# A lambda-layer block on one core: remainder taps in one burst, residual reloads on SyncE's queue, more output tiles through GpSimd

## The chip, the cores and the metric

One core of a Trainium2 chip runs the whole kernel. The metric is device time in microseconds, median of three executions. The profile is one further execution of the same program on the chip.

## The reference, cut to what matters

32 images of 512 channels and 64x64 pixels. Each passes group normalisation (32 groups) and then a bottleneck block whose middle is a lambda layer with 15x15 position taps.

```python
residual = x                                       # x is the normalised image
h = relu(bn(conv1x1(x, conv1_w)))                  # 512 -> 128 channels
q = bn(conv1x1(h, q_w)); k = softmax(conv1x1(h, k_w)); v = bn(conv1x1(h, v_w))
pos = position_lambdas(emb, v)                     # 15x15 convolution of v, 16 sets of taps
content = einsum('bkm,bvm->bkv', k, v)
h = einsum(q, content) + einsum(q, pos)            # 4 heads x 32 = 128 channels
h = relu(bn(h)); h = bn(conv1x1(h, conv3_w))       # 128 -> 512 channels
return x_in + relu(h + residual)
```

## The kernel before

Every engine runs its own program, and semaphores join them. One loop (31 passes) holds two halves, and a last image is written out behind it.

**The lambda half** (`lam`) works on image b in six units u = 0 to 5, three for each half of the pixels. Units 0 and 3 begin with `content` (L597, 16 matrix products that start the sums in PSUM banks of `ring[2]` and `ring[3]`). Each unit then has four steps i = 0 to 3. A step makes two weight slots of the next unit (`weights`, L498, bf16), which ScalarE or VectorE copies out of `ring[0]` and `ring[1]` (L691), and adds 16 products of the position taps (L643, fp32). The taps table holds 14 of 15 rows for one pixel row of each 8x8 block; `rest` (L607) adds the missing row as 64 very small fp32 products for each half, 22 rows deep and 16 columns wide. Before, `rest` runs in four pieces of 16, one behind each step of units 1 and 4. An fp32 product counts as two records of TensorE, a bf16 one as one; each record has its weight load beside it on the page's PEld.

Meanwhile SyncE's queue loads X (8 MB) of image b+1, VectorE takes its statistics (L863), and at the end of each half SyncE shuffles the sums S into h2 (L387, 16 transfers a half).

**The mixed half** follows a list of names, `mix_names()`. A name is a piece of work for one ring slot: c0 to c3 (L517, the first 1x1 convolution of image b+1 for a chunk of 1024 pixels), q and k (L524, L529), cl and cp (the content lambda, L545 and L549), o0.0 to o3.3 (L573, the 16 output tiles of image b, chunk and channel group), and w0.s and r0, r1 (the first weights of the next lambda half). TensorE, VectorE, ScalarE and GpSimd each walk the same list, so its order is the order on every engine. `placed` gives each name one of four ring slots in turn, and TensorE waits until the name that held the slot before has been read.

An output tile n = 4j+t needs the unnormalised X again as residual. X chunk j is therefore read a second time ("reload"). Before, ScalarE issues it right behind its relu of c_j (L776), on a queue of its own. A tile of `VEC_TILES` costs VectorE two passes (L1014 and L1017, both reading PSUM). A tile of `POOL_TILES` costs VectorE one pass (L1010) into T, one of two buffers that lie in S; then ScalarE applies relu (L730) and GpSimd adds (L1166). VectorE may start pool tile i only when GpSimd has finished pool tile i-2.

SyncE's program is one ordered queue too: in the mixed half it holds the q parts' store and reload (L349, L350, L356), v's store and reload (L363 to L374), and the 16 output stores (L395). A wait in it holds all that stands behind.

## Time and profile before

| | |
|---|---|
| median of 3 runs | 5229.73 us (5228.72 to 5236.8) |
| the profiled execution's own time | 5228.72 us |
| its span | 5227.0 us |
| TensorE matmul busy | 4672.8 us (89%), 49366 records |
| weight loads busy | 2740.0 us (52%) |
| VectorE busy | 2957.6 us (57%) |
| ScalarE busy | 2282.6 us (44%) |
| GpSimd busy | 748.4 us (14%) |
| mean granted TensorE clock | 0.926 |
| HBM | 219 GB/s over the span |

Read it as a kernel in which TensorE works nearly all the time, at a clock that is not always the full one, and in which no other engine is near its limit on average. Where the missing tenth of TensorE goes has to be read image by image.

### The profile page before, as it was taken

What the parts mean: (1) busy time and instruction counts of PE and PEld (TensorE: products, weight loads), DVE (VectorE), ACT (ScalarE), POOL (GpSimd) and SP (SyncE); (2) the same over time, 40 slices, a digit from 0 to 9 for tenths busy, and PEclk for the clock granted to TensorE, in tenths of its full rate; (3) what the DMA queues carried; (4) which work ended last, traced back from release to release, by engine and by line L of the source; (5) the groups of instructions that cost most, each with busy time, mean ns of one, the idle gap of its engine ahead of it and who ended that gap; (6) DMA issues with size and microseconds to landing.
All of it is one profiled execution on the core that took longest, in us unless ns stands there. A gap on an engine that the chain in (4) does not pass through costs nothing.

```text
span 5227.0 us, 121426 instructions
## 1 busy us (share of the span) xinstructions
PE 4672.8 (89%) x49366; PEld 2740.0 (52%) x49366; DVE 2957.6 (57%) x4695; ACT 2282.6 (44%) x2816; POOL 748.4 (14%) x433
## 2 busy tenths in 40 slices
PE   4899999899999899999899999999988999999897
PEld 2555555555455555555555555455555555555454
DVE  4465565565555565545656556556556555556553
ACT  1444444444444454444444444444444444445443
POOL 0011110111111111101111111111111111011111
PEclk8898999999999999999989998999999899989998
DMA  3678766678666787666786667876667876678765
GB/s 97 190 237 280 239 212 233 232 251 282 216 213 232 239 271 257 196 227 233 250 278 206 218 229 238 281 243 210 243 225 251 281 233 200 236 234 266 262 192 201
DMA packets 540244, 1217.09 MB, mean 233 GB/s; under 512 B 54312, under 2 KB 236588, under 8 KB 539820
## 3 DMA queue, kind: packets, MB, share of 16 engines
q1 hardware_dynamic: 474348, 950.15, 56.1%
q10 hardware_dynamic: 65472, 260.05, 14.0%
q8 instruction: 416, 6.82, 0.5%
q14 instruction: 8, 0.07, 0.0%
HBM read 777.68 MB, written 365.22 MB: 219 GB/s over the span
## 4 chain that ended last, share of the span: by engine, by line
PE 50%; issue 12%; DVE 12%; DMA 8%; SPq 7%; ACT 7%; POOL 2%; ACTq 0%; DVEq 0%; POOLq 0%
PE ring L498 13%; PE ring L643 13%; PE ring L517 9%; PE ring L573 6%; SPq L387 5%; DMA h<-S 4%; PE ring L597 4%; DMA X<-x_dram 3%; PE ring L524 2%; POOL X L1166 2%; ACT region L782 2%; PE ring L607 2%; DVE S L1010 2%; DVE ring L1014 2%; DVE region L965 2%
## 5 line engine op out<-in xcount | busy, mean ns | idle before, releaser
L691 ACT COPY region<-ring 126x1024 f32<-126x1024 f32 x1184 | 1163.2, 1015 | 1137.4 <-PE ring L498 1127.9
L573 PE MATMUL ring<-h,w3T 128*128 128x512 f32 x2048 | 1016.3, 637 | 130.7 <-DVE S L1010 82.1
L517 PE MATMUL ring<-X,w1e 128*128 128x512 f32 x2048 | 911.0, 598 | 49.7 <-DVE w1e L887 28.9
L498 PE MATMUL ring<-Qt,Ep 96*126 96x256 bf16 x5120 | 851.4, 308 | 101.3 <-ACT region L691 65.7
L643 PE MATMUL ring<-region,V 126*32 126x128 f32 x24576 | 875.2, 287 | 20.4 <-issue 20.4
L498 PEld LDWEIGHTS ring<-Qt,Ep 96*126 96x126 bf16 x5120 | 626.6, 152 | 346.9 <-issue 171.2
L643 PEld LDWEIGHTS ring<-region,V 126*32 126x32 f32 x24576 | 675.0, 115 | 240.6 <-issue 230.1
L691 DVE COPY region<-ring 126x1024 f32<-126x1024 f32 x352 | 430.1, 1222 | 630.7 <-PE ring L498 630.7
L863 DVE BATCH_NORM_STATS2 st<-X 128x6 f32<-128x512 f32 x1024 | 624.6, 677 | 207.2 <-DMA X<-x_dram 207.1
L573 PEld LDWEIGHTS ring<-h,w3T 128*128 128x128 f32 x2048 | 381.2, 199 | 570.2 <-issue 366.9
L517 PEld LDWEIGHTS ring<-X,w1e 128*128 128x128 f32 x2048 | 382.4, 190 | 527.9 <-issue 478.2
L965 DVE SCALAR_TENSOR_TENSOR region<-ring,pbi,region 64x512 f32<-64x512 f32 x256 | 179.4, 739 | 767.4 <-ACT region L782 766.3
L1166 POOL TENSOR_TENSOR X<-X,S 128x1024 f32<-128x1024 f32 x192 | 451.4, 2351 | 929.8 <-ACT S L730 929.8
L1014 DVE SCALAR_TENSOR_TENSOR ring<-X,r1cur,ring 128x1024 f32<-128x1024 f32 x320 | 410.5, 1283 | 128.1 <-PE ring L573 127.1
L1159 POOL TENSOR_TENSOR region<-region 64x1024 bf16<-64x1024 f32 x128 | 273.2, 2134 | 1331.0 <-ACT region L786 1331.0
L730 ACT ACTIVATE S<-S,bcur 128x1024 f32<-128x1024 f32 x192 | 220.2, 1147 | 540.4 <-DVE S L1010 540.4
L1017 DVE SCALAR_TENSOR_TENSOR X<-ring,bcur,X 128x1024 f32<-128x1024 f32 x320 | 411.0, 1284 | 11.4
L774 ACT ACTIVATE region<-ring,nb 128x1024 f32<-128x1024 f32 x128 | 142.0, 1109 | 574.1 <-DVE nb L894 300.9
L1152 POOL MEMSET region<- 64x224 f32 x32 | 13.0, 406 | 2209.6 <-PE ring L643 2165.7
L529 PEld LDWEIGHTS ring<-wkvT,region 128*128 128x128 f32 x2048 | 238.2, 191 | 103.9 <-issue 103.0
L710 ACT ACTIVATE h<-h,pbi,psc 128x1024 f32<-128x1024 f32 x128 | 151.2, 1229 | 272.6 <-DMA h<-S 272.6
L529 PE MATMUL ring<-wkvT,region 128*128 128x48 f32 x2048 | 254.1, 277 | 0.0
(127 smaller groups left out, 3069.5 us busy)
## 6 DMA issues: line engine op xcount, KB each, us to landing
X<-x_dram SPq DMA_DIRECT2D x132, 2048.0 KB, 21.0
out_dram<-X SPq DMA_DIRECT2D x512, 512.0 KB, 9.9
X<-x_dram ACTq DMA_DIRECT2D x124, 2048.0 KB, 9.4
Qt<-q_parts SPq DMA_DIRECT2D x768, 128.0 KB, 4.1
V<-v_windows SPq DMA_DIRECT2D x96, 1024.0 KB, 8.2
h<-S SPq DMA_DIRECT2D x1024, 64.0 KB, 2.0
q_parts<-region SPq DMA_DIRECT2D x128, 256.0 KB, 3.2
v_windows<-region SPq DMA_DIRECT2D x64, 512.0 KB, 5.8
```

The source lines that it names most:

```text
L498: last = nc.tensor.matmul(dst[0:TROWS, i * 256:(i + 1) * 256], taps(u, xo, yo), Q[:, :, xo * BLK + yo, :], start=(i % 2 == 0), stop=True, ...
L517: last = nc.tensor.matmul(dst[:, hh * HALF:(hh + 1) * HALF], w1e[:, c, :], X[:, j, c, hh * HALF:(hh + 1) * HALF], start=(c == 0), stop=(c ...
L529: last = nc.tensor.matmul(dst[:, i * KV:(i + 1) * KV], h1[:, j % 2, i * P:(i + 1) * P], wkvT[:, :], start=True, stop=True)
L573: last = nc.tensor.matmul(dst[:, yb * HALF:(yb + 1) * HALF], w3T[:, t, :], src, start=True, stop=True)
L643: last = nc.tensor.matmul(bank_of(i)[c * DV:(c + 1) * DV, (g % 4) * P:(g % 4 + 1) * P], V[0:TROWS, VSLOT[t], xb, yb * DV:(yb + 1) * DV], W ...
L691: return engine_copy(dst, src)
L863: return nc.vector.bn_stats(st[:, c, 2 * j + hh, :], X[:, j, c, hh * HALF:(hh + 1) * HALF])
L965: last = nc.vector.scalar_tensor_tensor(low[:, yb, :, :, :], psum, pbi[0:QC, 2:3], hi[:, yb, :, :, :], ALU.add, ALU.subtract)
L1014: nc.vector.scalar_tensor_tensor(src[:, :], X[:, j, t, :], r1cur[:, t:t + 1], src[:, :], ALU.mult, ALU.add).then_inc(whole_sum, 1)
L1017: nc.vector.scalar_tensor_tensor(X[:, j, t, :], src[:, :], bcur[:, t:t + 1], X[:, j, t, :], ALU.add, ALU.max).then_inc(out_ready, 1)
L1159: nc.gpsimd.tensor_tensor(q12[:, 1, cols], r1[:, j % 2, :], q12[:, 0, cols], ALU.subtract)\
L1166: nc.gpsimd.tensor_tensor(X[:, j, t, :], X[:, j, t, :], T[:, i % 2, :], ALU.add).then_inc(pool_out, 1)
```

## The change

Five edits go together.

- `rest` is no longer cut in four. All 64 products of a half stand right behind `content`, in unit 0 and unit 3, and the waits on their operands move there.
- The lists of output tiles change: VectorE's own fall from ten (0, 2, 3, 5, 7, 8, 10, 12, 13, 15) to six (1, 4, 7, 10, 13, 15); GpSimd's rise from six to ten.
- In the list of names, q3 and k3 move behind o1.1, cl behind o2.1, cp behind o2.2.
- The residual's reload leaves ScalarE. SyncE issues it (`refill`) and waits for c_j's last product first.
- SyncE's output stores are spread: tiles 0 to 7 now stand between the q and v transfers instead of 0 to 3.

```diff
-VEC_TILES = [0, 2, 3, 5, 7, 8, 10, 12, 13, 15]
+VEC_TILES = [1, 4, 7, 10, 13, 15]
...
-    order = ["c0", "nb", "c1", "q0", "k0", "o0.0", "o0.1", "c2", "q1", "k1", "o0.2", "o0.3", "c3", "q2", "k2", "q3", "k3",
-             "o1.0", "o1.1", "o1.2", "o1.3", "cl", "o2.0", "cp", "o2.1", "o2.2", "o2.3"]
+    order = ["c0", "nb", "c1", "q0", "k0", "o0.0", "o0.1", "c2", "q1", "k1", "o0.2", "o0.3", "c3", "q2", "k2",
+             "o1.0", "o1.1", "q3", "k3", "o1.2", "o1.3", "o2.0", "o2.1", "cl", "o2.2", "cp", "o2.3"]
...
+            def refill(b, j):
+                sp.wait_ge(c_full, (b + 1) * NCH + j + 1)
+                reload(b, j)
...
                 lam(b, False)
+                refill(b, 0)
+                refill(b, 1)
                 store_q(b + 1, 0)
+                store_out(b, 0)
                 load_q(b + 1, 0)
-                store_out(b, 0)
                 store_out(b, 1)
+                refill(b, 2)
                 store_q(b + 1, 1)
+                store_out(b, 2)
                 load_q(b + 1, 1)
-                store_out(b, 2)
+                store_out(b, 3)
+                refill(b, 3)
                 store_q(b + 1, 2)
-                store_out(b, 3)
+                store_out(b, 4)
                 load_q(b + 1, 2)
+                store_out(b, 5)
                 store_q(b + 1, 3)
                 store_v(b + 1)
                 load_q(b + 1, 3)
+                store_out(b, 6)
+                store_out(b, 7)
                 load_v(b + 1)
-                for n in range(4, 16):
+                for n in range(8, 16):
                     store_out(b, n)
...
-            def rest(half, i):
-                for g in range(4 * i, 4 * i + 4):
+            def rest(half):
+                for g in range(16):
...
                                 pe.wait_ge(clp_ready, b + 1)
+                                pe.wait_ge(vrem_in, b * 16 + 16)
+                                pe.wait_ge(rem_by_act, b + 1)
+                                pe.wait_ge(rem_by_dve, b + 1)
...
                                 content(HALF_OF[u])
-                            if u == 1:
-                                pe.wait_ge(vrem_in, b * 16 + 16)
-                                pe.wait_ge(rem_by_act, b + 1)
-                                pe.wait_ge(rem_by_dve, b + 1)
+                                rest(HALF_OF[u])
...
-                        if u % 3 == 1:
-                            rest(HALF_OF[u], i)
...
-                    if with_reload:
-                        act.dma_start(X[:, j, :, :], xv[im - 1, :, :, j * CHUNK:(j + 1) * CHUNK]).then_inc(res_in[j], 16)
```

How the instructions stand, in three places. Line numbers of the changed kernel are 8 to 12 higher behind the first edits. First TensorE at the start of a loop pass, unit 0: content (L597), then the taps (L643) and weights (L498) of the steps. Before:

```order
L498 MATMUL ring<-Qt,Ep 126x256 x8
L622 ISA
L623 ISA
L597 MATMUL ring<-Qt,CLp 32x512 x16
L635 ISA
L638 ISA
L639 ISA
L643 MATMUL ring<-region,V 32x128 x16
L482 REGISTER_ALU
L498 MATMUL ring<-Qt,Ep 126x256 x4
L482 REGISTER_ALU
```

After (content is L609, rest L619, taps L655, weights L510):

```order
L510 MATMUL ring<-Qt,Ep 126x256 x8
L634 ISA
L635 ISA
L637 ISA
L609 MATMUL ring<-Qt,CLp 32x512 x16
L619 MATMUL ring<-Qt 32x16 x64
L650 ISA
L651 ISA
L655 MATMUL ring<-region,V 32x128 x16
L494 REGISTER_ALU
L510 MATMUL ring<-Qt,Ep 126x256 x4
```

The 64 products of `rest` are one row now; before they stand behind the taps of unit 1, 16 at a time.

Second VectorE in the mixed half, from the last softmax step of k2 on. Before, q3's low part (L965) and k3's copies follow at once:

```order
L951 TENSOR_TENSOR kS<-kS,kst 128x128
L957 REGISTER_ALU
L965 SCALAR_TENSOR_TENSOR region<-ring,pbi,region 64x64x8 x2
L972 COPY kS<-ring 128x128
L849 REGISTER_ALU
L973 TENSOR_TENSOR region<-ring,vbias 128x256
L977 TENSOR_REDUCE kst<-kS 128x8
L849 REGISTER_ALU
```

After, tile 4 (two passes, L1022 and L1025) and tile 5 (one pass, L1018) stand ahead of q3 (L973) and k3:

```order
L959 TENSOR_TENSOR kS<-kS,kst 128x128
L1009 REGISTER_ALU
L1022 SCALAR_TENSOR_TENSOR ring<-X,r1cur,ring 128x1024
L1024 REGISTER_ALU
L1025 SCALAR_TENSOR_TENSOR X<-ring,bcur,X 128x1024
L1009 REGISTER_ALU
L1015 REGISTER_ALU
L1018 SCALAR_TENSOR_TENSOR S<-X,rcur,ring 128x1024
L965 REGISTER_ALU
L973 SCALAR_TENSOR_TENSOR region<-ring,pbi,region 64x64x8 x2
```

Third SyncE behind the second shuffle (L387), down to the second q store. Before:

```order
L387 DMA h<-S 32x512 x16
L347 ISA
L349 DMA q_parts<-region 64x1024
L350 DMA q_parts<-region 64x2x1024
L353 ISA
L356 DMA Qt<-q_parts 16x4x1024 x6
L394 ISA
L395 ISA
L395 DMA out_dram<-X 128x1024
L392 ISA
L395 ISA
L395 DMA out_dram<-X 128x1024
```

After, with the reloads (L344) and the first output store ahead of the q reload:

```order
L387 DMA h<-S 32x512 x16
L398 ISA
L344 ISA
L344 DMA X<-x_dram 128x4x1024
L398 REGISTER_ALU
L344 ISA
L344 DMA X<-x_dram 128x4x1024
L349 DMA q_parts<-region 64x1024
L350 DMA q_parts<-region 64x2x1024
L392 ISA
L395 DMA out_dram<-X 128x1024
L353 ISA
```

The two reloads of 2 MB stand ahead of the first q store on the same queue.

## Rows read from the trace of the kernel before

**Rows 1.** Answer for line 749 (first scalar work of each image): durations, first and last start.
```profile
L749 ACT ACT_TABLE_LOAD  x31: 1283/1283/1283, 152.3 to 4939.6; - x31
```

**Rows 2.** Windows: stretch, its us, busy us of PE, PEld, DVE, ACT, POOL, PEclk, DMA share, GB/s.
```profile
955.05:993.62 38.57, 36.05 (x626) 26.43 (x626) 19.89 (x30) 19.95 (x23) 0.00 (x0) 0.78 0.87 317
...
1115.80:1149.93 34.13, 30.41 (x625) 21.94 (x625) 19.88 (x30) 19.88 (x23) 0.00 (x0) 0.95 0.95 349
...
1149.93:1176.13 26.20, 25.09 (x589) 18.22 (x589) 15.79 (x39) 11.74 (x14) 0.58 (x3) 1.00 0.18 43
```

**Rows 3.** Timeline, TensorE, fast image: start us, us, line, operation, count, [idle before].
```profile
1115.80 3.84 PE L597 MATMUL ring<-Qt,CLp 96*32 96x512 bf16 x16
...
1128.76 0.44 PE L607 MATMUL ring<-Qt 22*32 22x16 f32 x32
...
1131.16 0.36 PE L607 MATMUL ring<-Qt 22*32 22x16 f32 x18
...
1133.16 0.31 PE L607 MATMUL ring<-Qt 22*32 22x16 f32 x14 [1.64 <-issue]
...
1139.49 0.44 PE L607 MATMUL ring<-Qt 22*32 22x16 f32 x32 [1.60 <-issue]
```

**Rows 4.** Timeline, TensorE, slow image, same stretch of the program.
```profile
972.81 0.40 PE L607 MATMUL ring<-Qt 22*32 22x16 f32 x14 [2.05 <-issue]
...
975.04 1.94 PE L643 MATMUL ring<-region,V 126*32 126x128 f32 x32
```

**Rows 5.** Timeline, TensorE, fast image, second half.
```profile
1162.89 0.44 PE L607 MATMUL ring<-Qt 22*32 22x16 f32 x32
...
1165.29 0.44 PE L607 MATMUL ring<-Qt 22*32 22x16 f32 x32
```

**Rows 6.** Page, part 3: queue, kind: packets, MB, share of 16 engines.
```profile
q8 instruction: 416, 6.82, 0.5%
```

**Rows 7.** The same part, DMA queues, for the stretch 1130.6 to 1131.5 us.
```profile
q8 instruction: 1, 0.02, 7.7%
```

**Rows 8.** Timeline, TensorE, output stage and next image's front.
```profile
1038.83 4.12 PE L573 MATMUL ring<-h,w3T 128*128 128x512 f32 x8 [0.37 <-ACT h L710]
...
1043.62 7.13 PE L517 MATMUL ring<-X,w1e 128*128 128x512 f32 x16 [0.67 <-DVE region L965]
...
1095.03 3.58 PE L573 MATMUL ring<-h,w3T 128*128 128x512 f32 x4 [2.95 <-DVE S L1010]
...
1098.40 0.75 PE L498 MATMUL ring<-Qt,Ep 96*126 96x256 bf16 x4
```

**Rows 9.** Timeline, ScalarE and SyncE: a reload, the shuffle, the first use of h2.
```profile
1021.32 10.11 SPq L387 DMA_DIRECT2D h<-S  x16
...
1028.18 0.38 ACTq L776 DMA_DIRECT2D X<-x_dram  x1
...
1037.54 1.24 ACT L710 ACTIVATE h<-h,pbi,psc 128x1024 f32<-128x1024 f32 x1 [8.38 <-DMA h<-S]
```

**Rows 10.** Page, part 6: issues, KB each, median us from issue to landing.
```profile
X<-x_dram ACTq DMA_DIRECT2D x124, 2048.0 KB, 9.4
...
h<-S SPq DMA_DIRECT2D x1024, 64.0 KB, 2.0
```

**Rows 11.** Timeline, VectorE: first and last step of its unbroken stretch.
```profile
1068.14 1.40 DVE L965 SCALAR_TENSOR_TENSOR region<-ring,pbi,region 64x512 f32<-64x512 f32 x2 [4.08 <-ACT region L782]
...
1093.71 1.27 DVE L1010 SCALAR_TENSOR_TENSOR S<-X,rcur,ring 128x1024 f32<-128x1024 f32 x1
```

**Rows 12.** Groups by line and shape: count, busy us, mean ns, idle before.
```profile
L1166 POOL TENSOR_TENSOR X<-X,S 128x1024 f32<-128x1024 f32 x192 | 451.4, 2351 | 929.8 <-ACT S L730 929.8
...
L1017 DVE SCALAR_TENSOR_TENSOR X<-ring,bcur,X 128x1024 f32<-128x1024 f32 x320 | 411.0, 1284 | 11.4
```

**Rows 13.** Answer for line 951: durations ns min/median/max.
```profile
L951 DVE TENSOR_TENSOR kS<-kS,kst x128: 291/1668/1675, 110.8 to 5064.9; 128x128 f32<-128x128 f32 x128
```

**Rows 14.** Timeline, SyncE: issues of the last q reload (six transfers).
```profile
1089.93 4.98 SPq L356 DMA_DIRECT2D Qt<-q_parts  x6
```

More of the change, by code:

```diff
@@ L763, in lam, with front @@
                         sums(b, 1, 2)
-            def front(name, at, im, with_reload):
+            def front(name, at, im):
                 kind, j = name[0], int(name[1])
@@ L809, in _ @@
                 elif name[0] in "cqk" and name[1] in "0123":
-                    front(name, AT_PRO, 0, False)
+                    front(name, AT_PRO, 0)
             with nc.Fori(0, B - 1, engines=OrderedEngineSet([act.engine]), hint_back_edge=True) as b:
@@ L817, in _ @@
                     elif name[0] in "cqk" and name[1] in "0123":
-                        front(name, AT_MIX, b + 1, True)
+                        front(name, AT_MIX, b + 1)
                     for n in late:
```

## The prediction, made before the changed kernel had run

> **What bounds the kernel now.** I read four views: the distance from one image to the next, the windows of two images, the timeline of TensorE inside them, and the timelines of the other engines where TensorE waits.
>
> The first scalar operation of a lambda half comes 31 times, from 152.3 to 4939.6 us [rows 1]: 4787.3 / 30 = 159.6 us for an image. Images are not alike. From `content` of unit 0 to `content` of unit 3 one takes 34.13 us at a granted clock of 0.95, another 38.57 us at 0.78 [rows 2]. All else being near equal (a period of 155.9 and 160.7 us for these two), the mean of 159.6 means about three slow images in four, so this stretch is 37.5 us on average. The second half of the units takes 26.20 us at full clock and is free of stalls [rows 2].
>
> Inside the fast image TensorE runs dry twice, at L607, for 1.64 and 1.60 us, and both times the view says "issue": it waited for no semaphore [rows 3]. The two places lie one block of program apart. From the 19th record of the second burst to the first of the fourth there are 14 + 32 records of L607, 64 of L643, 16 of L498, each with its weight load, and four register operations: 256 instructions. The instruction queue moved 6.82 MB in 416 packets for 98,732 matmuls and weight loads [rows 6], 237 for each packet, and one such packet starts in the 0.9 us around the first stall [rows 7]. So I read the stalls as waits for program code. In the slow image the same place costs 2.05 us and the taps behind it take 1.94 us for 32 records instead of about 1 us: half clock, 1.2 instead of 2.4 GHz [rows 4]. One stall and the half clock cost 38.57 - 34.13 = 4.4 us more than two stalls.
>
> How fast code comes: in the fast image the two stalls end at 1133.16 and 1139.49 us [rows 3], so a block of 256 instructions took 6.3 us there, with the DMA engines 95% busy. In the second half they are 18% busy [rows 2], and the same mix of L643, L607 and L498 (144 instructions in 2.40 us, the distance of two bursts [rows 5]) shows no stall: 256 instructions in 4.3 us are delivered.
>
> In the mixed half VectorE works from 1068.14 to 1094.98 us without a pause [rows 11], and the tiles that it frees decide when o3.0 may start (2.95 us of waiting) and w0.0 behind it, at 1098.40 [rows 8].
>
> **The change part by part, per image.** I take the profiled execution (5228.72 us, 1 us under the median) as base.
>
> *`rest` in one burst, unit 0.* The stretch without its two stalls is 34.13 - 3.24 = 30.9 us. A piece of 32 records takes 0.44 us at most [rows 3], 14 ns each, where the code is there; behind a stall 14 records took 0.31 us [rows 3], 22 ns each. The burst's 128 records take 1.8 us by the first and 2.8 by the second; I take 2.2, near the first since content (3.84 us for 16 products) gives time to prepare, against 1.8 in four pieces: +0.4. The stall: 256 instructions of the burst and the taps behind it are used up in about 3.0 us, and the block takes 6.3 us under X's loads, which run there as before: 3.3 us, and I add 0.1 for its tail: 3.4. Bounds 0 (the code is already there) and 5.0 (stalls of both kinds in one image). Low clock: burst and stall are over 5 us in which TensorE streams little; before, 2.05 us of idle time were enough for 4.4 + 1.2 = 5.6 us of loss in a region that went on with L607. Now the steps behind it hold only L643 and L498, as in the second half, which runs at 1.00 [rows 2]; I take under half of it, 2.6 us (bounds 0 and 5.6). Sum 30.9 + 0.4 + 3.4 + 2.6 = 37.3, against 37.5: -0.2.
>
> *`rest` in unit 3.* Before, 0 us of stall. Now the same burst, +0.4. With a block in 4.3 us or less and 3.0 us of use: 1.3 us of stall (bounds 0 and 3.3). That the clock falls here has half a chance, and costs a third of the 5.6 us if so, 1.9: +1.0. Sum +2.7.
>
> The Trainium skill, "Runtime: NRT & Kernel Launch", Instruction fetch mechanics, says that instructions come in 16 KiB blocks of 256 while the current ones run, and that crossing a block is mostly hidden. By that rule neither burst stalls, which is the second case below; the 1.64, 1.60 and 2.05 us [rows 3, 4] speak against it for dense tiny products, and the stall-free second half [rows 5] for it.
>
> The waits that move to unit 0 cost nothing: the copies of r0 and r1 are what the second weight slot waits for anyway, and the rest of v is issued behind the last q reload, about 1097, some 20 us ahead of content at 1115.80 [rows 3, 14].
>
> *Reload on SyncE's queue.* Before, the reload of chunk 0 goes out at 1028.18, in the middle of the second shuffle, and ScalarE waits 8.38 us for h2, until 1037.54 [rows 9]. A shuffle transfer takes 2.0 us in the median [rows 10], and the 16 issues end at 1031.4 [rows 9], so alone the last would land near 1033. Now the reload stands behind it. TensorE then saves its waits of 0.37 and 0.67 us [rows 8] and everything up to k2 is 1.0 to 1.3 us earlier. X chunk 0 (9.4 us to land [rows 10]) is there near 1041, where VectorE wants it: no cost. The later reloads, 2 MB each, stand ahead of q stores on one queue; reloads 0 to 2 have slack of over 10 us, reload 3 stands ahead of q store 2 and gives back nothing or 1 us.
>
> *Tiles and order.* Between the start of q2's pass and o3.0 VectorE handled tiles 5, 7, 8, 10 twice and now 4, 7, 10: one pass of 1.28 us less [rows 12]. Against it, ScalarE does tile 3's relu ahead of q2 (0.4 us later start), and GpSimd's addition for tile 5, 2.35 us [rows 12], falls on k3's softmax. L951, with both inputs in SBUF, takes 0.29 us alone and 1.67 us in most of its 128 runs [rows 13], held until GpSimd's operation ends; L978 has the same form and will now be held about 1.1 us. Net: 1.1 (earlier) - 0.4 + 1.3 - 1.1 = 0.9 us earlier at o3.0. w0.0 also needs the last q reload, whose six issues begin at 1089.93 and take 4.98 us [rows 14], landing about 2 us later, near 1097; that path does not get shorter, so w0.0 comes 0.6 to 1.2 us earlier than 1098.40. I take 0.9. Bounds: 1.5 earlier (the low clock behind the 2.95 us wait goes too) and 2.5 later (the queue, third case). ScalarE's four relus more and GpSimd's four additions more (4 x 2.35 = 9.4 us [rows 12]) lie in their idle time. Spread stores cost nothing; they bring X of the next image earlier, which VectorE's statistics do not need.
>
> *Sum.* -0.2 + 2.7 - 0.9 = +1.6 us an image, times 31 = +50 us. The last image: its lambda half +2.5; its output tiles end with VectorE, whose passes fall from 26 to 22, 5 us, of which TensorE's own 16 tiles leave some 3.5: -1. Together +49: 5228.7 + 49 = 5278 us.
>
> **The rivals.**
> 1. *The code is there in time (faster).* Content runs 3.84 us with 32 instructions, so the next blocks could be loaded ahead. Then unit 0 to 2 takes 30.9 + 0.4 and some low clock (0.9), 32.2 instead of 37.5; the second half +0.4; the mixed half -0.9: -5.8 an image, 5228.7 - 180 = 5049 us. With stalls of half the size in both units (1.7 and 0.7) and the low clock as forecast at half its cost (1.3 and 0.5), it is -3.2 + 1.6 - 0.9 = -2.5: 5151 us. For it: the second half and its missing stalls. Against it: two stalls where 144 instructions take 2.40 us, and the burst runs at twice that rate.
> 2. *The queue (slower still).* One queue works in order; 2 MB in front of q store 2 hold it some 5 us, q reload 2 follows, and all behind it. The slack is the 1.2 us between the last q landing and w0.0. If 3.5 us pass through to w0.0, it adds 3.5 x 31 = 108 us: 5386 us. It decides from the point where the last q reload is issued after 1091. Against it: the reloads have a share of the engines today as well.
> 3. *It cancels.* Unit 0 gives 1.8 us more than I take, through fewer slow images; 5229 us.
>
> **How the numbers follow.** Forecast 0.46 (its own range 5230 to 5345), rival 1 0.30 (5050 to 5218), rival 2 0.16, rival 3 0.08 (within 0.2% of 5229.7, what a measurement of this kernel can tell from no change). Of the forecast's 0.46, 0.02 lies within 0.2% and 0.01 below it. Faster 0.31, same 0.10, slower 0.59. Range: 5120 leaves out the lower half of rival 1's cases (0.10), 5355 most of rival 2 (0.10).
>
> **What would show it.** Behind each burst an idle time of TensorE put down to "issue": 3 us in unit 0, 1 to 1.5 us in unit 3, none at the taps of units 1 and 4. Low clock behind unit 0's burst, for 3 to 7 us, and unit 2 at full clock. ScalarE's first L710 near 13 us after the first L517 instead of 17.7. L978 with a maximum over 1 us. w0.0 about 78 us after the first L517. Wrong: units 0 to 2 at 33 us or less (rival 1), w0.0 waiting for q_parts (rival 2), units 3 to 5 over 31 us.

## The result, and the profile after

The changed kernel takes 5390.03 us, the median of 4 runs (5383.96 to 5400.19), against 5230.27 for the kernel before beside it: a ratio of 1.0305, 95% interval [1.0286, 1.0323]. The forecast was 5278 us with a range up to 5355. The sign was right, the size was a third of the measured one, and the missing part lies in the mixed half, where the forecast had expected a gain. The profiled execution has a span of 5396.0 us. Lines of the changed kernel: content L609, rest L619, taps L655, weights L510, output products L585, VectorE's output passes L1018, L1022 and L1025, and on SyncE reload L344, q store L349, q load L356, output store L395.

Parts 1, 2 (two rows) and 6 of its page:

```profile
PE 4680.3 (87%) x49366; PEld 2721.4 (50%) x49366; DVE 2873.9 (53%) x4567; ACT 2431.7 (45%) x2944; POOL 1047.7 (19%) x561
...
PEclk8898899988998898998899998899998899998998
DMA  3668766678666677666786666876667766678666
...
X<-x_dram SPq DMA_DIRECT2D x256, 2048.0 KB, 11.9
h<-S SPq DMA_DIRECT2D x1024, 64.0 KB, 2.0
```

Work moved as written: VectorE 84 us less, GpSimd 299 more. TensorE is busy for nearly as long as before, so the 169 us by which the span grew are almost all idle time. Its waits by releaser (us in total, times, longest):

```profile
PE ring L510 <- issue: 156.1, 63, 4.5
PE ring L585 <- DVE S L1018: 119.0, 31, 3.9
PE ring L510 <- DMA Qt<-q_parts: 108.6, 32, 7.6
```

The same releasers in the kernel before:

```profile
PE ring L573 <- DVE S L1010: 82.1, 31, 3.0
PE ring L607 <- issue: 71.7, 40, 2.3
PE ring L643 <- issue: 20.4, 11, 4.2
PE ring L498 <- DMA Qt<-q_parts: 9.9, 2, 8.0
```

"Issue" was 92 us at rest and taps and 4.7 at the weights. The weights, w0.0, now wait for the last q reload in every image.

I cut each image by its landmarks in TensorE's timeline, for images 1 to 29 (means in us; in brackets the low-clock time in it). "To w0.0" runs from the first product of c0. The rows of some experiments stand here too, each is told below.

| kernel | units 0-2 | units 3-5 to c0 | c0 to w0.0 | w0.0 to content | image | median, us |
|---|---|---|---|---|---|---|
| before | 37.50 (12.0) | 26.19 (0.0) | 78.44 (3.5) | 17.35 (6.1) | 159.49 | 5230 |
| changed | 37.05 (10.2) | 28.25 (1.2) | 81.07 (7.1) | 18.80 (10.1) | 165.18 | 5390 |
| changed, rest back | 37.38 (11.0) | 26.19 (0.0) | 80.88 (6.1) | 18.38 (8.4) | 162.84 | 5321 |
| changed, stores back | 37.39 (10.0) | 28.69 (2.7) | 78.35 (5.6) | 17.87 (7.1) | 162.31 | 5310 |
| before, burst only | 37.53 (10.7) | 28.76 (2.5) | 78.45 (3.8) | 17.72 (7.2) | 162.46 | 5317 |
| before, stores only | 37.27 (9.2) | 26.19 (0.0) | 84.42 (6.3) | 18.53 (8.0) | 166.40 | 5443 |
| before, reload 0 only | 37.78 (12.6) | 26.20 (0.0) | 76.70 (3.2) | 17.38 (6.0) | 158.07 | 5174 |
| before, four reloads | 37.78 (11.8) | 26.20 (0.0) | 78.77 (5.7) | 18.15 (7.6) | 160.89 | 5252 |

The forecast had -0.2, +2.7, -0.9 and nothing for these four columns. Measured: -0.45, +2.06, +2.63 and +1.45. The two lambda columns are near the forecast as sums. The other two are the miss: +4.1 us an image together, where -0.9 stood.

**The lambda half.** TensorE in unit 0 of one image: start us, us, line, operation, count, [idle before]:

```profile
1806.62 3.84 PE L609 MATMUL ring<-Qt,CLp 96*32 96x512 bf16 x16
1810.39 1.26 PE L619 MATMUL ring<-Qt 22*32 22x16 f32 x128
1811.62 1.08 PE L655 MATMUL ring<-region,V 126*32 126x128 f32 x32
1816.55 1.97 PE L510 MATMUL ring<-Qt,Ep 96*126 96x256 bf16 x8 [3.85 <-issue]
```

and in unit 3:

```profile
1679.10 3.84 PE L609 MATMUL ring<-Qt,CLp 96*32 96x512 bf16 x16
1682.87 1.41 PE L619 MATMUL ring<-Qt 22*32 22x16 f32 x128
...
1686.48 0.93 PE L510 MATMUL ring<-Qt,Ep 96*126 96x256 bf16 x7 [0.95 <-issue]
```

The burst, and behind it the wait for code: 3.85 us here (mean 3.8, 3.5 to 4.5 in all 29 images; forecast 3.4), 0.95 in unit 3 (mean 1.05, 0.65 to 1.69; forecast 1.3). In unit 0 it ends 1.3 to 1.6 us after the second 16 KB packet of the instruction queue behind content has come, in every one of the 29 images, which ties it to program code. The windows of such stretches; the last three numbers are the granted clock, the DMA share and GB/s:

```profile
1642.44:1679.10 36.66, 32.33 (x625) 22.69 (x625) 19.89 (x30) 19.84 (x23) 0.00 (x0) 0.86 0.82 294
1679.10:1706.71 27.61, 25.28 (x589) 18.06 (x589) 15.80 (x39) 11.75 (x14) 0.55 (x3) 1.00 0.17 41
```

They answer to [rows 2]: 36.7 us between before's 34.13 and 38.57, and 27.6 against 26.20.

**The mixed half.** ScalarE's relu of h2 comes 13.0 us after c0's first product, as forecast, and q store 2 is issued 1.6 us earlier than before (51.4 against 53.0 us after c0). At the half's end TensorE reads (against [rows 8]):

```profile
1781.40 2.55 PE L585 MATMUL ring<-h,w3T 128*128 128x512 f32 x4 [3.89 <-DVE S L1018]
1787.89 1.11 PE L510 MATMUL ring<-Qt,Ep 96*126 96x256 bf16 x4 [3.93 <-DMA Qt<-q_parts]
1788.79 3.62 PE L585 MATMUL ring<-h,w3T 128*128 128x512 f32 x4
```

o3.0 starts 74.7 us after c0, 0.9 earlier than before, which is the forecast's number (by terms that were off, see below). But w0.0 then waits 3.93 us for the last q reload, and o3.1 behind it takes 3.62 us for four products where the next took 1.88: the granted clock is 0.50 in the first stretch and 1.00 in the second. SyncE in the same image:

```profile
1756.38 0.35 SPq L395 DMA_DIRECT2D out_dram<-X  x1
1757.12 0.41 SPq L344 DMA_DIRECT2D X<-x_dram  x1
1758.01 0.50 SPq L349 DMA_DIRECT2D q_parts<-region  x1
1758.56 0.65 SPq L350 DMA_DIRECT2D q_parts<-region  x1
1760.68 0.35 SPq L395 DMA_DIRECT2D out_dram<-X  x1
1767.71 3.79 SPq L356 DMA_DIRECT2D Qt<-q_parts  x6
1771.76 0.36 SPq L395 DMA_DIRECT2D out_dram<-X  x1
1772.18 1.31 SPq L349 DMA_DIRECT2D q_parts<-region  x1
```

q store 2 (1758.01) lies behind reload 3 (1757.12) and its last part lands at 1767.69, 9.7 us after the first was issued; before, with the reload on ScalarE's queue, that took 5.3 (1072.86 to 1078.13); the means of 29 images are 9.4 and 5.4. Output store 4 (1760.68) waits 1.5 us for its tile, store 5 (1771.76) stands in front of q store 3. Relative to c0, q load 2 is issued at 60.9 us on average (before 58.4), q load 3 at 73.7 (70.4), and the last landing comes at 80.8 (77.7). Which of these entries on the queue costs what, the page can't say; that is what the experiments are for.

### The profile page after: what moved, and what is told of

It is laid out like the page before. It is cut to its first block, busy times and chain, and to the rows that moved or that the text cites. A ratio compares the mean times of both kernels' runs of the same rounds, so it can differ in the third digit from the quotient of the medians.

```text
span 5396.0 us, 121678 instructions
## 1 busy us (share of the span) xinstructions
PE 4680.3 (87%) x49366; PEld 2721.4 (50%) x49366; DVE 2873.9 (53%) x4567; ACT 2431.7 (45%) x2944; POOL 1047.7 (19%) x561
## 4 chain that ended last, share of the span: by engine, by line
PE 63%; SPq 11%; DMA 8%; issue 7%; DVE 6%; ACT 3%; POOL 1%; ACTq 0%; POOLq 0%; DVEq 0%
PE ring L529 16%; PE ring L510 15%; PE ring L655 12%; PE ring L585 7%; DMA q_parts<-region 6%; SPq L356 5%; PE ring L609 4%; PE ring L536 3%; PE ring L541 2%; SPq L363 2%; ACT region L701 2%; DMA Qt<-q_parts 2%; DVE region L701 2%; PE ring L619 2%; SPq L366 1%
## 5 line engine op out<-in xcount | busy, mean ns | idle before, releaser
L585 PE MATMUL ring<-h,w3T 128*128 128x512 f32 x2048 | 1047.9, 653 | 141.9 <-DVE S L1018 119.0
L510 PE MATMUL ring<-Qt,Ep 96*126 96x256 bf16 x5120 | 871.5, 309 | 341.2 <-issue 156.1
L1174 POOL TENSOR_TENSOR X<-X,S 128x1024 f32<-128x1024 f32 x320 | 750.7, 2351 | 1147.3 <-ACT S L740 1147.3
L510 PEld LDWEIGHTS ring<-Qt,Ep 96*126 96x126 bf16 x5120 | 622.3, 152 | 659.0 <-issue 483.6
L655 PE MATMUL ring<-region,V 126*32 126x128 f32 x24576 | 857.4, 283 | 18.0 <-DVE region L701 9.9
L655 PEld LDWEIGHTS ring<-region,V 126*32 126x32 f32 x24576 | 654.6, 113 | 143.5 <-issue 117.9
L585 PEld LDWEIGHTS ring<-h,w3T 128*128 128x128 f32 x2048 | 396.9, 207 | 547.8 <-issue 365.1
L740 ACT ACTIVATE S<-S,bcur 128x1024 f32<-128x1024 f32 x320 | 366.7, 1146 | 538.6 <-DVE S L1018 534.2
L973 DVE SCALAR_TENSOR_TENSOR region<-ring,pbi,region 64x512 f32<-64x512 f32 x256 | 179.4, 739 | 787.6 <-ACT region L790 566.8
L1018 DVE SCALAR_TENSOR_TENSOR S<-X,rcur,ring 128x1024 f32<-128x1024 f32 x320 | 405.6, 1275 | 121.7 <-PE ring L585 119.1
L1022 DVE SCALAR_TENSOR_TENSOR ring<-X,r1cur,ring 128x1024 f32<-128x1024 f32 x192 | 246.7, 1285 | 206.8 <-PE ring L585 202.4
L609 PE MATMUL ring<-Qt,CLp 96*32 96x512 bf16 x1024 | 245.8, 1092 | 7.2 <-DMA Qt<-v_rest 7.2
```

The costliest lines, as they stand in the source:

```text
L510: last = nc.tensor.matmul(dst[0:TROWS, i * 256:(i + 1) * 256], taps(u, xo, yo), Q[:, :, xo * BLK + yo, :], start=(i % 2 == 0), stop=True, ...
L585: last = nc.tensor.matmul(dst[:, yb * HALF:(yb + 1) * HALF], w3T[:, t, :], src, start=True, stop=True)
L609: nc.tensor.matmul(bank_of(k)[c * DV:(c + 1) * DV, :], CLp[:, :], Qg[:, :, c, half * 32:half * 32 + 32, 4 * k:4 * k + 4] .rearrange("p h n ...
L655: last = nc.tensor.matmul(bank_of(i)[c * DV:(c + 1) * DV, (g % 4) * P:(g % 4 + 1) * P], V[0:TROWS, VSLOT[t], xb, yb * DV:(yb + 1) * DV], W ...
L740: nc.scalar.activation(T[:, i % 2, :], T[:, i % 2, :], ACT.Relu, bias=bcur[:, n % CT:n % CT + 1]).then_inc(half_relu, 1)
L1018: nc.vector.scalar_tensor_tensor(T[:, i % 2, :], X[:, j, t, :], rcur[:, t:t + 1], src[:, :], ALU.mult, ALU.add).then_inc(half_sum, 1)
```

## The experiments

Each kernel was timed beside the kernel before, whose median lay between 5230 and 5239 us in those rounds; the ratio is to the one beside it, with its 95% interval. "Landing" is that of the last q reload, and times like it and w0.0 are means of images 1 to 29, in us after c0.

**First four: undo one edit of the changed kernel.** One kernel puts `rest` back into four pieces in units 1 and 4, one gives the reloads back to ScalarE, one has the tile lists of before, one the order of names of before. The diffs are the lines of the change shown above, reversed.

> The changed kernel with the remainder taps back in four pieces behind units 1 and 4, all else as changed. By phases the changed kernel is 0.3 us faster in units 0 to 2 and 1.9 us slower in units 3 to 5. Theory that these sums are the burst's whole effect: 1.6 us an image come back, about 5340 us (5325 to 5355). Theory that the stall and the low clock in unit 0 only moved, and that the mixed half is untouched by it: the same. If the burst also helps the mixed half (through the clock's phase), it comes out under 5325; if the pieces in unit 1 cost more now than in the kernel before, above 5360.

Measured: 5321.36, ratio to before 1.0163 [1.0143, 1.0183]. 2.3 us an image come back, 2.1 of them in units 3 to 5; 4 us under the expected range.

> The changed kernel with the four residual reloads issued by ScalarE behind its relu, as before; SyncE's order of stores stays changed. Theory queue: q store 2 stands behind 2 MB of reload 3 on one queue (issued 1758.0, landed 1767.7 us, against 5.3 us before), so the last q reload lands 3.6 us later and w0.0 waits 3.9 us for it. Without it the last q reload lands 3 to 4 us earlier, w0.0 comes when VectorE allows; against that the h shuffle shares its time with reload 0 again (1.0 to 1.3 us lost): net -2.5 to -3.5 us an image, 5280 to 5315 us. Theory order: q3's split is 3.2 us later because tiles 4 and 5 stand ahead of q3, and this holds the last q reload by itself: w0.0 gains under 1 us and loses 1, so 5375 to 5400 us.

Measured: 5359.30, 1.0218 [1.0181, 1.0254]; last landing 79.4, w0.0 at 80.0. Neither theory. Giving the reloads back takes 1.5 us off the landing's delay of 3.1 us, but that is a net sum: reload 0 goes back too, and with it the late h2 (relu at 17.8 us, q store 2 at 53.3 instead of 51.4).

> The changed kernel with the list of VectorE's tiles of before (ten of them), all else as changed. Theory queue: the last q reload sets w0.0, VectorE's passes only what comes before; tile 5 is VectorE's again, so GpSimd's split of q3 starts at once (about 1.5 us earlier) but SyncE is held by q store 2: within 0.3% of 5390, or 1 us an image slower where VectorE's extra passes now end after the last q reload (up to 5425). Theory tiles (GpSimd's additions hold k3's softmax and the split, and delay all): 1 to 2 us an image faster, 5330 to 5360 us.

Measured: 5359.83, 1.0233 [1.0214, 1.0253]; last landing 79.8, w0.0 at 80.0, o3.0 at 73.5 instead of 74.7. That is theory tiles' time: in this kernel the new tile lists make o3.0 1.2 us later, not earlier, and cost some 30 us.

> The changed kernel with the list of names of before (q3 and k3 ahead of the second chunk's tiles), all else as changed. Theory queue: q3's split is done 3 us earlier, but q store 3 stands behind q reload 2, which stands behind reload 3: under 0.7 us an image, 5370 to 5395 us. Theory order: the last q reload lands 3 us earlier, 5300 to 5335 us.

Measured: 5412.72, 1.0333 [1.0316, 1.0351]. o3.0 comes at 72.8 instead of 74.7, yet w0.0 stays at 81.2, with the last landing at 80.9. That is the plainest evidence for what bounds the half: VectorE gives back 2 us and nothing comes of it. The medians put this kernel 23 us above the changed one, above both theories; the two intervals (1.0316 to 1.0351 and 1.0286 to 1.0323) overlap, and the profiled images don't show the difference (165.15 and 165.18 us). In all four w0.0 follows the landing by 0.2 to 0.7 us on average.

**The output stores.** They were costed at nothing in the forecast. SyncE's list in the changed kernel, put back, reloads kept:

```diff
                 refill(b, 1)
                 store_q(b + 1, 0)
-                store_out(b, 0)
                 load_q(b + 1, 0)
+                store_out(b, 0)
                 store_out(b, 1)
...
                 store_q(b + 1, 2)
-                store_out(b, 4)
+                store_out(b, 3)
                 load_q(b + 1, 2)
-                store_out(b, 5)
                 store_q(b + 1, 3)
```

> The changed kernel with SyncE's output stores placed as before (1 to 4 of them between the q transfers, 12 behind the loads of v), the four reloads still on SyncE's queue. Theory A (the reloads in front of the q stores carry the delay of the last q reload; the stores' new places don't): last q reload lands near 80.5 us after the first L529 instead of 80.8, w0.0 near 81, time 5380 to 5395. Theory B (the output stores stand between the q transfers and hold them, by their waits and their 512 KB each; the changed kernel with only the reloads moved back kept 1.7 us of the 3.1 us of delay): landing near 79.1, w0.0 near 79.4, so 1.7 x 31 = 53 us less, 5335 to 5345.

Measured: 5310.12, 1.0149 [1.0132, 1.0166]; landing 77.7, w0.0 78.4. That is 80 us less than the changed kernel: theory B's direction, and 25 us under its range. The reverse, the kernel before with only the spread stores:

> The kernel before with only the output stores spread on SyncE's queue as in the changed kernel (stores 0 to 7 between the q transfers and the loads of v); the reloads stay with ScalarE. Theory A (store 0 stands ahead of q load 0, store 4 ahead of q load 2, and each waits for its tile; the spread stores are the mixed half's loss): q load 2 issued 1.5 to 2.5 us later than 58.4, the last q reload lands 1.5 to 3 us later than 77.7, w0.0 the same, 5229 + 31 x 2.3 = 5280 to 5320. Theory B (the stores hold only together with the reloads in front of them): within 15 us of the kernel before.

Measured: 5443.06, 1.0408 [1.0385, 1.0432], 210 us slower, more than the whole change and over twice the most that was expected (5320). SyncE there, from q store 2 on:

```profile
1600.07 0.49 SPq L349 DMA_DIRECT2D q_parts<-region  x1
1600.61 0.63 SPq L350 DMA_DIRECT2D q_parts<-region  x1
1610.89 0.35 SPq L395 DMA_DIRECT2D out_dram<-X  x1
1611.28 3.86 SPq L356 DMA_DIRECT2D Qt<-q_parts  x6
```

and its waits:

```profile
SPq L395 <- POOL X L1170: 377.9, 84, 9.4
```

Output store 4 holds the queue until 1610.89, 9.4 us, for a tile that GpSimd adds late, and only then goes q load 2, whose data had landed at 1605.06, 6.2 us before. In the kernel before this row reads

```profile
SPq L395 <- POOL X L1166: 72.2, 62, 4.7
```

With the names of before, tile 4 is made behind q3 and k3, and with the tile lists of before GpSimd has it: q load 2 goes at 64.3 us after c0. In the changed kernel with one of the two put back it goes at 60.8 (names) or 59.7 (tiles). So each of those edits alone spares the spread stores the worst; together they don't remove their cost.

**The reloads.** The kernel before, with the reload of chunk 0 alone moved behind the second shuffle (the diff shown), and with all four moved:

```diff
                 lam(b, False)
+                refill(b, 0)
                 store_q(b + 1, 0)
...
-                    if with_reload:
+                    if with_reload and j:
```

> The kernel before with only the reload of X chunk 0 moved to SyncE's queue, behind the second shuffle; chunks 1 to 3 stay with ScalarE. Theory A (the shuffle's data come 4.7 us earlier, and the passes up to k2 about 1 us earlier, while nothing stands ahead of the later q stores): first L720-line relu at 13 us instead of 17.7, q stores 1 us earlier, w0.0 0.5 to 1.0 us earlier, 5200 to 5215. Theory B (w0.0 follows the last q reload, which follows the splits of q3 on VectorE, and these don't start earlier): within 5 us of the kernel before.

Measured: 5173.81, 0.9884 [0.9868, 0.9901]: 59 us faster than before. The last q reload lands at 76.2 and w0.0 comes at 76.7, 1.7 us earlier, more than the 0.5 to 1.0 expected. SyncE's waits for q store's data fall (L356, 363.9 us against 390.2 before).

> The kernel before with all four reloads on SyncE's queue, reload 3 ahead of q store 2, output stores where they were. Theory A (a reload ahead of a q store costs no time of its own, since c3's pass is over long before q2's split): as with reload 0 alone, last q reload at 76.2, w0.0 at 76.7, 5165 to 5185. Theory B (the 2 MB ahead of q store 2 make that transfer and q load 2 later: in the changed kernel with the stores back the last landing was 77.7, 1.5 us later than with reload 0 alone): landing near 77.5, 5200 to 5225.

Measured: 5251.73, 1.0033 [1.0019, 1.0048]; landing 78.5, w0.0 at 78.8. Neither theory: 27 us above B's range. Moving chunks 1 to 3 as well turns 59 us of gain into 19 of loss. Which of the three costs it was not run one by one; the traces show q load 1 going out 1.2 us later and q load 2 2.4 us later. q store 2 goes at the same 51.1 us in both, q load 2 at 56.9 in the one and 59.2 in the other. SyncE's waits for the q stores' data:

```profile
SPq L356 <- DMA q_parts<-region: 363.9, 97, 5.3
```

with chunk 0 alone, and with all four

```profile
SPq L356 <- DMA q_parts<-region: 476.3, 97, 6.9
```

The Trainium skill, "DMA: Bandwidth & Descriptors", Queues, rings and completion order, says that each issuing engine has its own row of rings, consumed in order, and that a DMA engine takes turns between rows. This agrees with the rows here: q store 2 lands 5.7 us after its issue on average with reload 3 on the other row, and 8.1 us with the 2 MB in front of it on its own row, all else in these two kernels the same but reloads 1 and 2.

**Both at once.** The changed kernel with SyncE's whole list of before and so the reloads on ScalarE, and the one with stores back and reload 3 behind q load 2:

> The changed kernel with SyncE's whole order of before and the reloads issued by ScalarE again; the burst, the tile table and the pass order stay as changed. Theory A (the queue's order is the whole of the mixed half's loss): last q reload lands near 77.7, w0.0 near 78.2 as before, and with what is left, the burst (2.3 us an image), 5229 + 70 = 5300 to 5320. Theory B (with fewer VectorE tiles and another order the splits of q come later, whatever the queue does): landing 79 or later, 5335 or more.

Measured: 5362.45, 1.0245 [1.0228, 1.0262]: theory A missed. The landing is at 77.8 as it expected, but w0.0 comes at 79.8, since o3.0 is now the later one (76.7, against 75.6 in the kernel before). With the late h2 of before, the new tile lists and order cost 45 us over the burst alone.

> The changed kernel with the output stores placed as before and the reload of chunk 3 behind q load 2 instead of ahead of q store 2 (with the stores back alone it is 5310 us, q load 2 at 59.0, last landing 77.7, w0.0 78.4). Theory A (the 2 MB of reload 3 hold q store 2, as in the kernel before with four reloads, where they cost w0.0 2.1 us): q load 2 at 56.8 to 57.5, last landing 76 to 76.8, w0.0 near 76.8, 5250 to 5275. Theory B (q3's split, which the changed kernel's order puts later, sets q store 3 at 62.8 whatever the queue does): landing 77.5 to 77.8, w0.0 78.2 to 78.5, within 10 us of 5310.

Measured: 5300.16, 1.0123 [1.0096, 1.0151]: theory B's time, but not its reason. q load 2 goes at 55.3 us, earlier than in any kernel so far, q store 3 at 61.1; but q store 3 then lands 9.0 us after its issue, against 3.9 with reload 0 alone, and the last landing is at 77.3. The 2 MB stand in front of another q transfer.

**The burst.**

> The kernel before with only rest in one burst behind content (units 0 and 3). Theory A (its costs add up with the others: -2.3 us an image was measured when it alone was undone in the changed kernel): units 0 to 2 near 37.0, units 3 to 5 near 28.2, 5295 to 5305. Theory B (part of its cost is hidden by, or caused by, the other edits, as the low clock of the leads is): within 15 us of the kernel before, or more than 100 above it.

Measured: 5317.44, 1.0156 [1.0128, 1.0183], 85 us: 12 us over theory A, units 3 to 5 at 28.76. Added to the kernel before, the burst costs 3.0 us an image; taken from the changed one it gave 2.3.

**Why code is late.** The forecast read the stall as a code block delayed by X's loads. The changed kernel, with only a quarter of the next image's X loaded (it leaves out 6 of 8 MB):

```diff
-                sp.dma_start(X[:, j, :, :], xv[im, :, :, j * CHUNK:(j + 1) * CHUNK]).then_inc(x_in[j], 16)
+                sp.dma_start(X[:, j, 0:tiles, :], xv[im, :, 0:tiles, j * CHUNK:(j + 1) * CHUNK]).then_inc(x_in[j], 16)
```

> The changed kernel with only one of the four channel tiles of each X chunk loaded for the next image (it leaves out three quarters of that load, 6 of 8 MB moved in the lambda half; reloads for the residual are whole). Theory A (the burst's stall in unit 0 is code arriving slowly under X's loads): idle time of TensorE in units 0 to 2 falls from 4.4 to about 2.5 us as in units 3 to 5 with 2.4, low clock falls from 10.2 to 3 us or less, the stretch from 37.05 to 30 to 33 us, 5200 to 5290 (the mixed half's transfers change little, as X is in by then). Theory B (the stall has nothing to do with the transfers): the stretch stays within 1 us of 37.05, over 5350.

Measured: 5383.26, 1.0293 [1.0272, 1.0315]; 36.75 us and 10.4 of low clock in units 0 to 2: theory B's numbers. The stall behind the burst fell from 3.8 to 3.1 us on average (1.9 to 4.3). But the DMA engines' share was still 1.0 until 6 us behind content, where the queue works off the output stores first, and under 0.3 only from 10 us on. The run had not unloaded the place that it was to test. So three quarters of the stores of tiles 8 to 15 were left out as well:

> The changed kernel with a quarter of each X chunk loaded for the next image, and only a quarter of output tiles 8 to 15 stored (it leaves out 6 MB of loads and 3 MB of stores an image); so the DMA engines are empty when unit 0 begins, which they weren't with X's loads alone cut (there the share was 1.0 until 6 us behind content, and the stall 2.6 to 4 us). Theory A (code blocks come slowly when the DMA engines are full): the second and third code packets start under 5 us apart instead of 6.3 to 7.1, the stall behind the burst is 0 to 1.5 us, units 0 to 2 take 30 to 33 us with under 4 us of low clock. Theory B (the code behind the loop's jump comes late by itself): packets 7 us apart as now, a stall of 3.5 us or more, units 0 to 2 over 36 us.

Measured: 5302.22, 1.0126 [1.0095, 1.0158]; units 0 to 2 at 33.76 us with 6.3 of low clock. Its window from content to the end of the stall:

```profile
1445.68:1452.99 7.31, 6.06 (x177) 2.38 (x176) 1.23 (x1) 0.20 (x1) 0.00 (x0) 0.73 0.50 196
```

the same window of the changed kernel:

```profile
1806.62:1816.55 9.93, 6.08 (x177) 2.38 (x176) 1.23 (x1) 0.12 (x1) 0.00 (x0) 0.67 1.03 403
```

and TensorE in the former:

```profile
1449.45 1.26 PE L620 MATMUL ring<-Qt 22*32 22x16 f32 x128
1450.66 1.08 PE L656 MATMUL ring<-region,V 126*32 126x128 f32 x32
1452.99 1.97 PE L511 MATMUL ring<-Qt,Ep 96*126 96x256 bf16 x8 [1.25 <-issue]
```

The same program, the same place, 1.25 us instead of 3.85 (0.95 to 1.75 in 27 of 29 images, none in two), at a DMA share of 0.50 over the window instead of 1.03. The first three code packets start at -0.1, 4.9 and 8.5 us from content's start (medians), against 0.4, 7.5 and 13.7, and the stall again ends 1.2 to 1.6 us after the second has come. So two thirds of the stall are traffic. Leaving out three quarters of X's loads alone took 0.7 us off it; a kernel with only the stores cut was not run, so that the stores carry the rest is inferred. The last 1.2 us, about what unit 3 shows, are there without that traffic, and their cause stays open. Theory A's 30 to 33 us and 4 us of low clock are missed, by 0.8 and 2.3 us.

**Can `rest` be cheaper than before?** On the kernel before with reload 0 moved, eight pieces behind the steps of units 0 and 1 (3 and 4), and eleven behind those of all three:

```diff
-            def rest(half, i):
-                for g in range(4 * i, 4 * i + 4):
+            def rest(half, k):
+                for g in range(2 * k, 2 * k + 2):
...
-                        if u % 3 == 1:
-                            rest(HALF_OF[u], i)
+                        if u % 3 < 2:
+                            rest(HALF_OF[u], 4 * (u % 3) + i)
```

> The kernel before with the reload of chunk 0 on SyncE's queue (5174 us) and rest in eight pieces of 16 products each, behind the steps of units 0 and 1 (3 and 4), in place of four pieces in unit 1 (4). Theory A (the stalls come where TensorE uses instructions faster than the code blocks arrive; thinner pieces lower the peak from 144 in 2.4 us to about 112 in 2.2): the stretch of units 0 to 2 falls from 37.8 to 34 to 36.5 us, with less issue idle time and less low clock, 5060 to 5135. Theory B (the block under X's loads is late anyway, since even steps without rest use 80 instructions in 2 us, about as fast as 256 in 6.3): 37 to 38 us, 5160 to 5185.

Measured: 5117.44, 0.9774 [0.9751, 0.9797], the fastest kernel of this study: 113 us below before, 273 below the changed kernel. Two of its stretches of units 0 to 2:

```profile
1254.67:1290.47 35.80, 31.89 (x625) 22.50 (x624) 20.22 (x30) 20.57 (x23) 0.00 (x0) 0.95 0.93 341
1411.69:1445.37 33.68, 31.89 (x627) 22.51 (x626) 20.23 (x30) 20.70 (x23) 0.00 (x0) 0.95 1.00 363
```

The mean is 35.22 us with 5.7 of low clock, against 37.78 and 12.6 without the spread. What went is mostly the half clock, not the idle time (2.7 us against 3.2). Units 3 to 5 pay 0.3 us for it (26.54 against 26.20).

> The kernel before with reload 0 on SyncE's queue and rest in eleven pieces of six products behind the steps of units 0 to 2 (3 to 5). Theory A (thinner still, fewer stalls): units 0 to 2 at 33 to 35 us instead of 35.2, low clock 2 to 5 instead of 5.7, 5060 to 5110. Theory B (what is left of stalls comes from the steps' own code, 80 instructions in 2 us, and unit 2 now has stalls too): 35 to 36.5 us, 5110 to 5160.

Measured: 5136.72, 0.9828 [0.9804, 0.9853]; 36.05 us: theory B. Eleven pieces, thinner than eight, bring nothing more.

> The kernel before with reload 0 on SyncE's queue and rest in eight pieces (5117 us), and output stores 0 to 3 moved behind the loads of v, so that no output store stands ahead of a q transfer. Theory A (each store ahead of a q transfer costs it its 512 KB and its wait): q loads 0.5 to 1.5 us earlier, last landing 75 to 76 instead of 76.5, w0.0 75.5 to 76.5, 5075 to 5105. Theory B (the last landing follows the splits of q3, which don't move; and the outputs pile up behind w0.0, beside the leads): landing 76.3 to 76.6, w0.0 the same, leads slower, 5115 to 5150.

Measured: 5214.01, 0.9961 [0.9946, 0.9975], 97 us slower than with the four early stores. Neither theory: the last q reload lands at 73.5, 3 us earlier, and w0.0 comes only 0.6 earlier (76.3), since o3.0 (73.9) bounds it then. And units 0 to 2 take 39.44 us. TensorE there, and VectorE beside it:

```profile
1453.88 1.11 PE L499 MATMUL ring<-Qt,Ep 96*126 96x256 bf16 x4 [3.20 <-DVE region L691]
```

```profile
1449.05 3.66 DVE L863 BATCH_NORM_STATS2 st<-X 128x6 f32<-128x512 f32 x6 [9.42 <-DMA X<-x_dram]
1452.62 1.21 DVE L691 COPY region<-ring 126x1024 f32<-126x1024 f32 x1
```

All 16 stores are issued late, so the next image's X comes late; VectorE waits 9.42 us for it, does its statistics in one piece and lets TensorE wait for a copy of weights that stands behind them: 3.3 us an image in units 0 to 2, against 0.8 with the four early stores.

## Why the prediction was wrong, point by point

1. **Spread stores, "cost nothing": wrong, and the largest part of the miss.** Put back, they give 80 us of the 160. A store on the queue that carries q costs its wait for the tile, and its 512 KB stand ahead of the q transfer. The forecast asked what GpSimd and ScalarE had free, but for the edit on SyncE it didn't name what was queued behind each waiting store. The row that should have warned it is SyncE's wait on GpSimd's tiles, shown above, 72.2 us in the kernel before, with a single store of a GpSimd tile ahead of the last q transfers.
2. **Reload 3 "gives back nothing or 1 us": wrong.** Alone on the kernel before, reloads 1 to 3 cost 78 us (5251.73 against 5173.81), 2.5 us an image. The forecast did put the last landing near 1097, 1.4 us ahead of w0.0 [rows 8, 14] (0.75 on average, as measured), but took the path to it as fixed. The second case, the queue, named the place and the sign (w0.0 waits for q_parts), had 0.16, and came with 3.5 us to w0.0; measured are 2.6. Its sum of 5386 us is 4 us from the 5390 measured, and that is luck: it priced the 2 MB alone and left out the stores, which carry 80 us, and the leads.
3. **h2 earlier: right, and too small.** The relu is at 13.0 us. With it alone o3.0 comes 1.9 us earlier (73.7 instead of 75.6). On the kernel before the edit is worth 59 us, 1.9 us an image (1.4 in the table, 1.7 at w0.0), against the 1.0 to 1.3 in the text.
4. **Tiles and order: the 0.9 us at o3.0 is right by luck.** The forecast added 1.1 for h2 and -0.2 for tiles and order (-0.4 + 1.3 - 1.1). Measured are 1.9 for h2 alone, and with tiles and order (and the burst) on the kernel before, reloads and stores where they were, o3.0 comes 1.1 us later (76.7 against 75.6): one of VectorE's passes less did not make up for what the new lists and order hold up. Two errors of about 0.8 us cancelled, and w0.0 hung on something else. What tiles and order are worth together depends on the queue: 45 us of loss with the reloads on ScalarE. With the reloads on SyncE it was not measured alone; 5251.73 plus the burst's 69 to 85 us would be 5321 to 5337, against the 5310.12 measured, so a small gain there is inferred, not shown. In the changed kernel the tile lists alone cost 30 us.
5. **Unit 0: right as a sum, by terms that were off.** The burst takes 1.3 us, not 2.2 (the forecast carried the 14 and 22 ns a record of short pieces over to 128 records); the stall 3.8, not 3.4. -0.45 against -0.2.
6. **Unit 3: the steps were right, the sizes off.** Stall 1.05 against 1.3, the burst 0.3 us shorter than the four pieces where +0.4 stood, about 0.7 us through low clock against 1.0, and 0.3 us of waiting for a copy of weights that was not in the sum: +2.06 against +2.7. The measured cost of the whole edit, 69 to 85 us, is what -0.2 + 2.7 gave, 78.
7. **The leads: no term.** They cost 1.45 us an image, with 4.0 us more at low clock. With the stores back, and w0.0's wait for the q reload nearly gone with them, it is 0.5 and 1.0 us. That the wait costs clock behind it fits this and the 0.50 read at o3.1; no run changed the wait alone.

Terms in 31 images: 4.1 us x 31 = 127 us from points 1, 2 and 7, where the forecast had -28.

## What to carry to other kernels

Before moving a transfer in an ordered queue, write down for each entry what it waits for and which later entry feeds the engine that ends the stage; an entry with a wait delays all behind it, and one without still puts its bytes ahead of them. Moving one transfer can pay where moving four does not: reload 0 behind the shuffle that it had disturbed gained 59 us, reloads 1 to 3 ahead of q stores lost 78. Both the early and the late placement of the output stores were slower here than the one between. And a dense run of tiny products cost waiting for code and low clock, so try spreading it thin before gathering it.

## What the runs showed of the hardware

- 128 records of 16 columns ran in 1.26 to 1.43 us in the changed kernel, 10 to 11 ns each; a piece of 32 took 0.44 us [rows 3], 14 ns each, and a piece of 16, in the last kernel above, 0.31 us. An estimate from these three: 8 to 10 ns a record and 0.15 to 0.2 us more for a piece as a whole.
- The second code block behind content started 7.1 us after the first at a DMA share of 1.0, and 5.0 us after it at 0.50 over the window (medians). The Trainium skill, "Runtime: NRT & Kernel Launch", Instruction fetch mechanics, calls the crossing of a block mostly hidden; the stalls of 3.85, 1.25 and 0.95 us here differ from that for dense code, and the measurement decides.
- GpSimd's additions, 320 instead of 192, hold VectorE in more than operations with two SBUF inputs. Answer by line and shape, of after:

```profile
L986 DVE TENSOR_TENSOR kS<-kS,kst 128x128 f32<-128x128 f32 x128 | 71.1, 556 | 4.4
...
L1000 DVE CAST clh<-clt 96x32 bf16<-96x32 f32 x32 | 39.2, 1224 | 1.1
```

and of before:

```profile
L978 DVE TENSOR_TENSOR kS<-kS,kst 128x128 f32<-128x128 f32 x128 | 37.3, 291 | 4.4
...
L992 DVE CAST clh<-clt 96x32 bf16<-96x32 f32 x32 | 5.7, 177 | 1.1
```

In the image at 1706 us the cast runs from 1778.18 to 1779.57, and GpSimd's addition ends at 1779.53. The forecast expected the first (L978 there), not the second, a plain cast of 96x32. The Trainium skill, "GPSIMD Engine Reference", Specifications, says that its SBUF interfaces are shared with VectorE's instructions that have two SBUF inputs or run in a mode with two ports; the cast's 1.05 us more would be of the second kind, though no run here shows in which mode it ran.
